# Weight and code loads issued by ScalarE in place of SyncE, a third slot in the rotary stage, and new instruction orders on all engines

**Trace summary.** How to read it: one execution, slowest core, us unless ns; L and a number is a source line. 1 busy time by engine, 2 the same in 40 slices (tenths; PEclk the granted TensorE clock), 3 DMA queues, 4 the chain that set the end, 5 groups by cost and what they waited for, 6 DMA issues and landing times.

```text
span 734.1 us, 14585 instructions
## 1 busy us (share of the span) xinstructions
PE 670.6 (91%) x4512; PEld 386.1 (53%) x4512; DVE 616.9 (84%) x1518; ACT 507.3 (69%) x1308; POOL 424.6 (58%) x332
## 2 busy tenths in 40 slices
PE   3678999999899999999998999999999999999974
PEld 2264455746466464745556464664547455564631
DVE  6678988697898988788897978689899888779885
ACT  3559496676859587675967769495877859586750
POOL 3685727575376836866186753767358571858300
PEclk9799999999999999999999999999999999999999
DMA  9645754365573753465564654536645653533335
GB/s 327 193 130 124 164 116 101 75 172 123 121 159 82 202 135 70 94 154 144 129 138 100 174 102 107 130 82 178 146 77 152 159 130 73 101 101 80 62 84 149
DMA packets 139276, 94.38 MB, mean 129 GB/s; under 512 B 105920, under 2 KB 106176, under 8 KB 139200
## 3 DMA queue, kind: packets, MB, share of 16 engines
q1 hardware_dynamic: 139056, 93.38, 52.4%
q10 hardware_dynamic: 144, 0.07, 0.0%
HBM read 45.18 MB, written 2.10 MB: 64 GB/s over the span
## 4 chain that ended last, share of the span: by engine, by line
PE 48%; DVE 21%; DMA 10%; ACT 8%; issue 7%; SPq 5%; POOL 2%; DVEq 0%; ACTq 0%; POOLq 0%
DVE part L877 9%; DMA rope_sin<-part 7%; PE ps_o L1273 5%; PE ps_o L1275 5%; PE ps_o L1274 5%; PE ps_proj L1178 5%; PE ps_proj L1179 4%; DVE rope_sin L885 3%; PE ps_proj L1159 3%; PE ps_proj L1161 3%; PE ps_proj L1160 3%; PE ps_o L1222 2%; DVE prob L924 2%; PE ps_o L1224 2%; PE ps_o L1223 2%
## 5 line engine op out<-in xcount | busy, mean ns | idle before, releaser
L433 POOL TENSOR_TENSOR rot<-part,const 128x512 f32<-128x512 f32 x80 | 116.5, 1465 | 120.4 <-DVE part L877 120.4
L877 DVE SCALAR_TENSOR_TENSOR part<-ps_proj,q_scale,part 128x512 f32<-128x512 f32 x192 | 143.0, 745 | 12.6 <-ACT part L599 7.0
L441 POOL TENSOR_TENSOR rot<-rot,rope_sin 128x512 f32<-128x512 f32 x80 | 109.8, 1372 | 46.3 <-DVE rope_sin L885 46.3
L1178 PE MATMUL ps_proj<-xnT_hi,wq_code 128*128 128x512 f16 x256 | 98.9, 386 | 15.9 <-ACT part L599 8.8
L924 DVE SCALAR_TENSOR_TENSOR prob<-ps_s,rowinv,prob 128x128 f16<-128x128 f32 (+1 forms) x256 | 91.2, 408 | 10.5 <-ACT prob L640 9.3
L1273 PE MATMUL ps_o<-wb_hi,aT_hi 128*128 128x512 f16 x256 | 97.7, 382 | 2.1 <-DVE acc L947 1.6
L1179 PE MATMUL ps_proj<-xnT_lo,wq_code 128*128 128x512 f16 x256 | 98.5, 385 | 0.0
L1274 PE MATMUL ps_o<-wb_lo,aT_hi 128*128 128x512 f16 x256 | 97.3, 380 | 0.0
L1275 PE MATMUL ps_o<-wb_hi,aT_lo 128*128 128x512 f16 x256 | 97.3, 380 | 0.0
L885 DVE TENSOR_TENSOR rope_sin<-rope_sin,const 128x512 f32<-128x512 f32 x80 | 70.4, 880 | 24.1 <-DMA rope_sin<-part 24.0
L453 POOL TENSOR_TENSOR qT_lo<-rot,qT_hi 128x512 f16<-128x512 f32 x64 | 75.7, 1193 | 17.9 <-ACT qT_hi L613 17.8
(11 more groups left out here) (112 smaller groups left out, 1850.8 us busy)
## 6 DMA issues: line engine op xcount, KB each, us to landing
code_ring<-codes SPq DMA_DIRECT2D x80, 256.0 KB, 3.4
rope_sin<-part SPq DMA_DIRECT2D x160, 128.0 KB, 2.3
scale_buf<-scales SPq DMA_DIRECT2D x40, 256.0 KB, 4.8
w_stage<-w SPq DMA_DIRECT2D x32, 256.0 KB, 2.9
yacc<-x SPq DMA_DIRECT2D x4, 512.0 KB, 5.6
pT<-prob SPq DMA_TRANSPOSE x64, 3.8
scale_buf<-x SPq DMA_DIRECT2D x1, 1024.0 KB, 5.8
b_stage<-x SPq DMA_DIRECT2D x1, 1024.0 KB, 6.5
```

The source lines that it names most:

```text
L433: nc.gpsimd.tensor_tensor(rot[:, n % SLOTS, :], part[:, n % SLOTS, :], cos_t, ALU.mult).then_inc(cos_done, 1)
L441: nc.gpsimd.tensor_tensor(rot[:, n % SLOTS, :], rot[:, n % SLOTS, :], rope_sin[:, n % SLOTS, :], ALU.add).then_inc(rope_done, 1)
L877: nc.vector.scalar_tensor_tensor(out=part[:, n % SLOTS, :], in0=ps_proj[k % 2][:, :], scalar=scale, in1=part[:, n % SLOTS, :], op0=ALU.mul ...
L1178: nc.tensor.matmul(ps_proj[k % 2][:, :], w, xnT_hi[:, k, tokens], start=True, stop=False)
```

**Timings so far.**

| what | value |
|---|---|
| time, median of 3 runs | 733.03 us (731.93 to 733.63) |
| profiled execution: its own time / its span | 735.95 us / 734.1 us |
| TensorE (PE) busy | 670.6 us (91%) |
| VectorE (DVE) busy | 616.9 us (84%) |
| ScalarE (ACT) busy | 507.3 us (69%) |
| GpSimd (POOL) busy | 424.6 us (58%) |
| loads of codes, scales, W1 and W2 | 80, 40 and 32 issues, 256 KB each |

**Task.**

```python
def attention(x):                       # x is the layer-normalised input, [4, 256, 512]
    q = x @ dequant(q_codes, q_scales)  # 32 heads of 128; dequant: (codes - 8) * scale per 128 rows
    k = x @ dequant(k_codes, k_scales)  # 8 heads
    v = x @ dequant(v_codes, v_scales)  # 8 heads
    q, k = rope(q), rope(k)             # rotary embedding
    attn = softmax(causal(q @ k.T * 128 ** -0.5))
    return (attn @ v) @ dequant(o_codes, o_scales)

def ffn(x):                             # hidden width 2048
    return gelu(x @ inter_w + inter_b) @ output_w + output_b

xn = layernorm(x)
out = x + attention(xn) * silu(ffn(xn))
```

**Modification.** The loads of codes, scales, W1 and W2 keep their waits and move from SyncE's list to ScalarE's, which issues them on its own queue. K and Q codes of the first group are issued ahead of ScalarE's turns, the other first loads inside them. The rotary buffers `part`, `rope_sin` and `rot` have three slots in place of two. The turns of all five engines are put in a new order; TensorE and GpSimd now transpose and normalise all eight token tiles before they come to the first K tile. What is computed stays the same.

```diff
-SLOTS = 2
+SLOTS = 3
...
         def _(sp):
-            def load_codes(g, j):
-                ...
-            def load_w1(g, k):
-                ...
-            def load_w2(g, k):
-                ...
-            for i in range(TT // 2):
+            for i in range(2):
                 sp.dma_start(yacc[:, 2 * i:2 * i + 2, :], x_tiles[:, 2 * i:2 * i + 2, :]).then_inc(x_landed[i], 16)
             sp.dma_start(k_scale[:, :], k_scales_d).then_inc(qk_scale_landed, 16)
             sp.dma_start(q_scale[:, :], q_scales_d).then_inc(qk_scale_landed, 16)
-            load_codes(0, 0)
-            load_codes(0, 1)
+            for i in range(2, 4):
+                sp.dma_start(yacc[:, 2 * i:2 * i + 2, :], x_tiles[:, 2 * i:2 * i + 2, :]).then_inc(x_landed[i], 16)
             sp.dma_start(const[:, P:], const_d[:, P:]).then_inc(table_landed, 16)
-            for j in (6, 7, 8, 9, 2, 3, 4, 5):
-                load_codes(0, j)
...
         def _(act):
+            def load_codes(g, j):
+                ...
+                act.dma_start(code_ring[:, j, :], codes_d[NC * g + j, :, :]).then_inc(code_landed[j], 16)
+                if name in SCALED:
+                    ...
+                    act.dma_start(scale_buf[:, i, :], scales_d[NS * g + i, :].partition_broadcast(P)
+                                 ).then_inc(scale_landed[i], 16)
+            def load_w1(g, k):
+                ...
+                act.dma_start(w_stage[:, k % 2, :], w1_d[f, :, k, :]).then_inc(w_landed[k % 2], 16)
+            def load_w2(g, k):
+                ...
+                act.dma_start(w_stage[:, k % 2, :], w2_d[f, :, k, :]).then_inc(w_landed[k % 2], 16)
...
+            load_codes(0, 0)
+            for j in range(6, 10):
+                load_codes(0, j)
             sqrt(0)
             read_k(0)
             xT_hi(0, 0)
             xT_hi(0, 1)
-            read_v(0)
             sqrt(1)
             xT_hi(0, 2)
             xT_hi(0, 3)
-            split_hi_v(0)
...
             for turn in range(10):
-                first_partial(turn - 1, "Q3")
+                load_w2(turn - 1, 0)
+                load_w1(turn - 1, 0)
+                load_codes(turn, 1)
                 rot_hi(turn - 1, "Q1")
...
         # PE, order of the first projections
-            for turn in range(10):
+            for turn in range(14):
...
-                project(turn, "K0", 0)
+                project(turn - 4, "K0", 0)
...
-                transpose_x(turn, 4)
+                transpose_x(turn - 1, 5)
...
+                transpose_x(turn - 1, 6)
...
+                transpose_x(turn - 1, 7)
...
+                transpose_x(turn, 4)
```

More of the change, by code:

```diff
@@ L327, in _ @@
             sp.dma_start(q_scale[:, :], q_scales_d).then_inc(qk_scale_landed, 16)
-            load_codes(0, 0)
-            load_codes(0, 1)
+            for i in range(2, 4):
+                sp.dma_start(yacc[:, 2 * i:2 * i + 2, :], x_tiles[:, 2 * i:2 * i + 2, :]).then_inc(x_landed[i], 16)
             sp.dma_start(const[:, P:], const_d[:, P:]).then_inc(table_landed, 16)
-            for j in (6, 7, 8, 9, 2, 3, 4, 5):
-                load_codes(0, j)
             sp.dma_start(b1_col[:, :], b1_d).then_inc(bias_landed, 16)
             sp.dma_start(b2_row[:, :], b2_d.partition_broadcast(P)).then_inc(bias_landed, 16)
[L336 to L342, removed]
+            for turn in range(17):
+                store(turn - 9, 5)
+                swap(turn - 1, "Q3")
+                store(turn - 9, 6)
+                transpose_prob(turn - 2, 3, 1)
                 transpose_prob(turn - 1, 0, 0)
@@ new lines, in _ @@
+            for turn in range(13):
+                rope_cos(turn - 5, "Q6")
+                rope_sum(turn - 5, "Q6")
+                rope_cos(turn - 5, "Q7")
+                rot_lo(turn - 5, "Q6")
+                rope_sum(turn - 5, "Q7")
+                rot_lo(turn - 5, "Q7")
+                scale_v(turn - 4)
+                rope_cos(turn - 4, "K0")
+                scale_b(turn - 4, 0)
+                normalise_tokens(turn - 1, 7)
+                split_lo_v(turn - 4)
+                rope_cos(turn - 4, "Q0")
+                rope_sum(turn - 4, "K0")
+                rope_cos(turn - 4, "Q1")
+                rope_sum(turn - 4, "Q0")
+                rot_lo(turn - 4, "K0")
+                rot_lo(turn - 4, "Q0")
+                rope_sum(turn - 4, "Q1")
+                rope_cos(turn - 4, "Q2")
+                rot_lo(turn - 4, "Q1")
+                rope_cos(turn - 4, "Q3")
+                rope_sum(turn - 4, "Q2")
+                rope_sum(turn - 4, "Q3")
+                rot_lo(turn - 4, "Q2")
+                rot_lo(turn - 4, "Q3")
+                scale_b(turn - 4, 1)
+                normalise_tokens(turn, 4)
+                scale_b(turn - 4, 2)
+                scale_b(turn - 4, 3)
+                normalise_tokens(turn, 5)
+                split_lo_b(turn - 4, 0)
+                split_lo_b(turn - 4, 1)
+                split_lo_b(turn - 4, 2)
+                split_lo_b(turn - 4, 3)
+                normalise_tokens(turn, 6)
+                rope_cos(turn - 4, "K1")
+                rope_cos(turn - 4, "Q4")
+                rope_sum(turn - 4, "K1")
+                rope_cos(turn - 4, "Q5")
+                rope_sum(turn - 4, "Q4")
+                rot_lo(turn - 4, "K1")
+                rot_lo(turn - 4, "Q4")
+                rope_sum(turn - 4, "Q5")
+                rot_lo(turn - 4, "Q5")
@@ L520, in _ @@
             act.dma_start(const[:, 0:P], const_d[:, 0:P]).then_inc(ident_landed, 16)
+            def load_codes(g, j):
+                if not exists(g):
+                    return
+                name = CHUNKS[j]
+                if name == "K":
+                    after(act, k_read, g)
+                elif name == "V":
+                    after(act, v_read, g)
+                elif name[0] == "B":
+                    after(act, b_read, 4 * (g - 1) + int(name[1]) + 1)
+                else:
+                    after(act, q_read, 4 * (g - 1) + int(name[1]) + 1)
+                act.dma_start(code_ring[:, j, :], codes_d[NC * g + j, :, :]).then_inc(code_landed[j], 16)
+                if name in SCALED:
+                    i = SCALED.index(name)
+                    if name == "V":
+                        after(act, v_scaled, g)
+                    else:
+                        after(act, b_scaled, 4 * (g - 1) + i)
+                    act.dma_start(scale_buf[:, i, :], scales_d[NS * g + i, :].partition_broadcast(P)
+                                 ).then_inc(scale_landed[i], 16)
+            def load_w1(g, k):
+                if g % 2 == 0 or g > 5 or g < -1:
+                    return
+                f = (g + 1) // 2
+                if k < 2:
+                    after(act, w2_lo_done, 4 * f + k - 1)
+                else:
+                    after(act, w1_lo_done, 4 * f + k - 1)
+                act.dma_start(w_stage[:, k % 2, :], w1_d[f, :, k, :]).then_inc(w_landed[k % 2], 16)
+            def load_w2(g, k):
+                if g % 2 or not 0 <= g <= 6:
+                    return
+                f = g // 2
+                if k < 2:
+                    after(act, w1_lo_done, 4 * f + k + 3)
+                else:
+                    after(act, w2_lo_done, 4 * f + k - 1)
+                act.dma_start(w_stage[:, k % 2, :], w2_d[f, :, k, :]).then_inc(w_landed[k % 2], 16)
             def read_k(g):
@@ L712, in _ @@
+                load_w2(turn - 1, 1)
+                v_split_hi(turn - 1, 0)
                 split_hi_w2(turn - 1, 0)
-                exps(turn - 1, 0, 0)
-                v_split_hi(turn - 1, 0)
                 rot_hi(turn - 1, "Q2")
                 exps(turn - 1, 0, 1)
+                tanh(turn - 2, 6)
                 rot_hi(turn - 1, "Q3")
-                aT_split_hi(turn - 2, 3, 1)
                 split_hi_w2(turn - 1, 1)
-                v_split_hi(turn - 1, 1)
                 prob_hi(turn - 1, 0, 0)
@@ L722, in _ @@
                 prob_hi(turn - 1, 0, 1)
+                aT_split_hi(turn - 2, 3, 1)
+                load_w2(turn - 1, 2)
+                v_split_hi(turn - 1, 1)
                 exps(turn - 1, 0, 2)
                 exps(turn - 1, 0, 3)
+                gelu(turn - 1, 0, 0)
                 split_hi_w2(turn - 1, 2)
-                gelu(turn - 1, 0, 0)
                 prob_hi(turn - 1, 0, 2)
-                prob_hi(turn - 1, 0, 3)
-                split_hi_w2(turn - 1, 3)
+                tanh(turn - 2, 7)
@@ L730, in _ @@
                 h_split_hi(turn - 1, 0, 0)
-                tanh(turn - 2, 6)
                 gelu(turn - 1, 0, 1)
                 first_partial(turn - 1, "K1")
+                prob_hi(turn - 1, 0, 3)
+                tanh(turn - 1, 0)
+                tanh(turn - 1, 1)
+                load_w2(turn - 1, 3)
+                h_split_hi(turn - 1, 0, 1)
                 split_hi_b(turn - 1, 0)
                 split_hi_b(turn - 1, 1)
-                exps(turn - 1, 1, 0)
```

(261 more changed lines are left out.)

318 lines of the change are left out of this document (49 added, 269 removed).

**Forecast.** The prediction took TensorE to bound the kernel, busy 605.4 of 630 us in the middle. From 733.0 us it took 4.5 for the rotary chain, added 1.5 for delays and took 2 at the start: 728 us, range 719 to 738.

**After the run.** New time over old: 1.0849, so slower.

The kernel after takes 795.35 us (792.13 to 797.47), against 732.92 us before: a ratio of 1.0849, with a 95% interval from 1.0806 to 1.0892. The prediction of 728 us, with a range of 719 to 738, missed it by 67 us and on the wrong side.

What follows compares the result with a forecast made beforehand.

Steps and rivals of the forecast that it cites:

- TensorE bounds the kernel and the change can only move its idle time: Whole kernel: TensorE's work stays as it is; only its 63.5 us of idle time can move, 24.6 us in the middle.
- The third slot and an unblocked SyncE gain 4 to 5 us: Middle, rotary chain: about half of TensorE's 8.9 us of waits for partial sums is gained, 4 to 5 us.
- The 152 issues cost ScalarE about 61 us and fit into its idle time: Middle: ScalarE issues 152 loads at about 0.4 us each, 61 us more work, against 174.3 us idle.
- small delays: Middle: delays of ScalarE's splits and evictions from the added issues may cost TensorE 1 to 2 us.
- The strongest way to a slower kernel: ScalarE stands at the loads' waits, 741 us: All eight groups: ScalarE, waiting at loads, holds up exponentials and evictions over a microsecond each, ending at about 741 us.
- The start moves by -2 us, the end not at all: Start: first K tile some 7 us later, V projection perhaps 2 us earlier; end: no rotary work, no change.

**Why the prediction was wrong.**

The main cause: ScalarE's new list issues six transfers of 256 KB, the next group's weights, within 4.3 to 4.8 us at a point of each group where a transpose of the probabilities and a rotary swap are needed at once and the engines run out of other work (in the third of the seven groups all five are idle for 4 us). Beside them the transpose lands in 10.4 to 12.6 us instead of 3.7, the swap in about 10 us instead of 2.3, and TensorE stands still for 6.2 to 8.4 us in each of seven groups, 51.2 us in all. With those six loads issued at two other points of the same list, by the same engine, the kernel took 739.9 us instead of 795.4.

- **TensorE bounds the kernel and the change can only move its idle time.** True of where to look, and only half used. Idle time can also be added: in the middle it went from 24.6 to 74.7 us. Busy time did not stay either: it rose by 10.9 us, by the clock, as told below. The forecast counted what could be taken away and put a price of 1 to 2 us on what could come in.
- **The third slot and an unblocked SyncE gain 4 to 5 us.** The mechanism of the slot was right and its size a little high. With the third slot alone the kernel before took 732.4 us against 735.6 beside it, 3.4 us less by the ratio of 0.9953. ScalarE's wait of 43.2 us for a slot was gone, and TensorE's waits for the partial sums fell from 8.9 to 6.1 us. The part about SyncE was wrong: it no longer passes a blocked load, but in each of seven groups one swap now landed in 9.0 to 11.1 us, since the loads held it up on the DMA engines and no longer in the list. VectorE's wait for swaps rose from 24.0 to 79.6 us; with these six loads at other points of ScalarE's list it was 30.3 us.
- **The 152 issues cost ScalarE about 61 us and fit into its idle time.** This is the step that failed. An issue does take about 0.4 us of ScalarE (0.34 to 0.46 us for the six loads of one group), and that did fit: with all issues still on it, and only six loads of a group in other places, 55.5 us came back. But the loads were priced by the time of the engine that issues them alone, with 1 to 2 us for small delays, and what they do to the transfers beside them stood at nothing; that cost TensorE 51.2 us of waiting and a lower clock. What each of them runs beside was not asked, though the new list shows it: two of the four loads of weights for the output projection and two of the four for Q stand around the evictions of the second of four batches, where SyncE's list has that batch's transpose and a swap. In the list before, the same six transfers were spread over 10 us and finished ahead of that transpose, which landed in 3.6 us.
- **The strongest way to a slower kernel: ScalarE stands at the loads' waits, 741 us.** Slower it was, but not by this way. ScalarE's longest wait in all is for TensorE (88.9 us for the attention product), which is itself waiting for the transpose. With these six loads of a group taken off ScalarE and issued by SyncE at about the same moment, the time stayed at 798.6 us (behind the transpose) and 781.0 us (ahead of it).
- **The start moves by -2 us, the end not at all.** In the first 60 us TensorE is busy for 35.0 us after and 35.7 us before. The V projection begins at 41.7 us before and at 41.8 us after, though all eight transposes of the tokens now come first and the first K tile is swapped at 28.0 us in place of 20.3. The 2 us did not come, and the end is 42.2 us long in place of 44.1.

The second queue is not the cause by itself. Behind the transpose on one queue, the loads left it quick (3.7 to 4.3 us) and made the next swap late, with a stall of TensorE of like length (55.4 us in all) by way of VectorE. Ahead of it, they made it land in 5.9 to 8.3 us. In the three orders tried at this point, the order chose which small transfer was late, and one of them always was. The page "DMA: Bandwidth & Descriptors" of the Trainium skill, in the section "Issuing engines are not separate DMA queues", says that DMAs started by different engines run on the same 16 DMA engines and interleave; the trace agrees, with 52.5% and 47.3% of those engines' time held by the two queues during the stall. The section "Queues, rings and completion order" of the same page of the Trainium skill says that each DMA engine serves the queues in turn, a packet at a time. By that rule the transpose shares the engines with loads of another queue even if they are issued after it. The landing times agree: it took 11.7 us between the loads of the other queue, and 3.7 to 4.3 us ahead of them on its own. That the turns go by packets no run here shows.

The stalls also cost clock. In the windows of 2 us around the third of the seven stalls, the first columns behind the window are its length and the busy times of TensorE's matmuls, its weight loads, VectorE, ScalarE and GpSimd; then come the granted clock (1.00 is full speed), the DMA engines' busy share as the profile counts it, and GB/s:

```profile
278.00:280.00 2.00, 0.00 (x0) 0.00 (x0) 0.03 (x1) 1.12 (x5) 1.94 (x2) 1.00 1.12 234
280.00:282.00 2.00, 0.00 (x0) 0.00 (x0) 0.00 (x0) 0.00 (x0) 0.00 (x0) 1.00 1.31 132
282.00:284.00 2.00, 0.00 (x0) 0.00 (x0) 0.00 (x0) 0.00 (x0) 0.00 (x0) 0.61 0.99 120
284.00:286.00 2.00, 0.51 (x2) 0.26 (x3) 0.00 (x0) 0.00 (x0) 0.00 (x0) 0.50 0.81 180
286.00:288.00 2.00, 2.00 (x9) 1.09 (x8) 1.57 (x4) 0.39 (x1) 1.02 (x1) 0.50 0.03 8
```

TensorE did nothing from 278 us on, and its clock fell to 0.50, the lower of its two levels (1.2 of 2.4 GHz), before the transpose landed at about 285.4 us. From 280 to 284 us no computing engine has any work, while the DMA engines are full. After the stall matmuls of 256 columns took 0.42 us in place of 0.27. Over the run TensorE's busy time grew by 10.9 us for the same matmuls; the 768 FFN matmuls of 256 columns, some of which follow the stalls, took 0.286 us on average in place of 0.273.

What stays open: with the burst taken apart the kernel is still 0.75% slower than the kernel before, although it has the third slot, which alone is worth 0.47%. These 1.2% are some 9 us. In that run's trace the wait of TensorE that grew most is the one for VectorE's low half of V, 11.2 us against 2.2 us in the kernel before; whether it makes up these 9 us, and which of the new orders or remaining loads brings it, no run shows.

**What to carry to other kernels.**

A load that is moved to another engine's queue is not priced by its issue time alone: list the small transfers that are waited for (swaps, transposes) and see which loads are under way beside each, in the order of the new lists. Prefetches belong where no small transfer is about to be waited for: at two other points of the list the same loads, four and two at a time, left the kernel within 0.75% of its old time. Beside this transpose two transfers a group cost 5.8 us in all (not clear of noise), four 38.8 us and six 55.5 us. In the profile look at the longest landing time of a transfer and not at its median, which was 3.8 us for the transposes before and after, while the longest rose from 7.5 to 12.6 us.

**What the runs showed of the hardware that was not expected.**

The DMA engines can be full while they move little. In the 13 us around the third stall they were busy for the whole time and moved 188 GB/s on average, where the first 20 us of the kernel before showed 332 GB/s at a busy share of 0.92; of the 2715 packets 1713 were under 512 B. A swap that stays within the chip's own buffers, 128 KB in each half, took 9.6 us beside the transpose and the loads from HBM, and 2.2 us at its quickest.
